# Left half of a row gather: one-hot products on TensorE replaced by indirect DMAs on GpSimd

### What does this kernel compute?

```python
def reference(x, ...):          # x: 1 x 2048 ids, 0 to 127; hidden size 512
    h = rms_norm(rms_norm(emb_table[x]) @ proj_weight.T)
    h = h + attention(layernorm(h))     # one head, 512 wide, over the 2048 tokens
    h = h + mixture(layernorm(h))       # 8 experts, top 2, inner width 704
    return h                            # 1 x 2048 x 512, float32

def mixture(x):
    ...
    for e in range(8):
        g, u = split(x @ w_gate_up[e].T)
        out = out + (silu(g) * u) @ w_down[e].T * comb[:, e:e + 1]
    return out
```

### What was edited?

The left 256 columns of the 128 rows are copied by ScalarE to SBUF and written to a DRAM tensor of 128 x 256 float32. GpSimd then issues 16 indirect DMAs, one for each block of 128 tokens: each reads 128 rows of 1 KB, chosen by the token's id, into the left half's staging space in SBUF. The ids for this arrive in a further load of 8 KB, and VectorE fixes negative ones with three small operations. SyncE stores the left half in four groups of four blocks, the first three ahead of all stores of the right half and the fourth ahead of the third of these. The products that gathered the left half and the copies of their banks are gone. The right half is gathered as before.

```diff
@@ -109,6 +109,7 @@
             "p (j d) -> p j d", j=TB) for n in range(2)]
+        left_rows = nc.dram_tensor("left_rows", (P, HW), F32).ap()
 
@@ -116,6 +117,8 @@
         ids_f = sb("ids_f", [TB, 2, P])
+        tokens_sb = sb("tokens_sb", [P, 2, TB], I32)
+        tokens_f = sb("tokens_f", [P, 2, TB])
         ids_b = sb("ids_b", [P, P], BF16)
@@ -145,7 +148,7 @@
 
-        row_hi, row_lo = (t[:, :, :].rearrange("p c v -> p (c v)") for t in (x2T_hi, x2T_lo))
+        row_hi, row_lo = (t[:, :, :].rearrange("p c v -> p (c v)")[:, 0:HW] for t in (x2T_hi, x2T_lo))
 
@@ -168,11 +171,9 @@
 
-        GATHERS = [(0, j, 2) for j in range(0, TB, 2)] + [(1, j, 2) for j in range(0, TB - 2, 2)] + [
-            (1, TB - 2, 1), (1, TB - 1, 1)]
-        LEFT = sum(n == 0 for n, _, _ in GATHERS)
-
-        STORES = [[0, 1], [2, 3], [4, 5], [6, 7], [8, 9], [10, 11], [12, 13], [14], [15, 16]]
+        GATHERS = [(j, 2) for j in range(0, TB - 2, 2)] + [(TB - 2, 1), (TB - 1, 1)]
+        STORES = [[0, 1], [2, 3], [4, 5], [6], [7, 8]]
+        GROUPS = 4
         assert TB == 16
@@ -224,16 +228,17 @@
 
-            n, j, blocks = GATHERS[i]
+            j, blocks = GATHERS[i]
             src = gather_bank[i % GATHER_BANKS][:, 0:blocks * HW].rearrange("p (j d) -> p j d", j=blocks)
             eng.wait_ge(gathered, i + 1)
-            eng.wait_ge(hi_done, DC * (UNITS - 2 + 2 * n))
-            eng.wait_ge(lo_done, DC * (UNITS - 2 + 2 * n))
+            eng.wait_ge(hi_done, DC * UNITS)
+            eng.wait_ge(lo_done, DC * UNITS)
             if done is even_out:
-                eng.activation(staged[n][:, j:j + blocks, :], src, ACT.Copy).then_inc(done, 1)
+                eng.activation(staged[1][:, j:j + blocks, :], src, ACT.Copy).then_inc(done, 1)
             else:
-                eng.tensor_copy(staged[n][:, j:j + blocks, :], src).then_inc(done, 1)
-
+                eng.tensor_copy(staged[1][:, j:j + blocks, :], src).then_inc(done, 1)
+
+        out_rows = out.rearrange("(p j) d -> p j d", j=TB)
         block = ctx.enter_context(nc.Block())
@@ -266,16 +272,24 @@
 
-            out_rows = out.rearrange("(p j) d -> p j d", j=TB)
+            def store_left(n):
+                blocks = slice(n * TB // GROUPS, (n + 1) * TB // GROUPS)
+                sp.wait_ge(left_in[n], 16 * TB // GROUPS)
+                sp.dma_start(out_rows[:, blocks, half_cols[0]], staged[0][:, blocks, :]).then_inc(left_stored, 16)
+
+            for n in range(GROUPS - 1):
+                store_left(n)
             for loads in STORES:
-
+                if loads is STORES[2]:
+                    store_left(GROUPS - 1)
                 if any(i % 2 == 0 for i in loads):
                     sp.wait_ge(even_out, loads[-1] // 2 + 1)
                 if any(i % 2 == 1 for i in loads):
                     sp.wait_ge(odd_out, (loads[-1] + 1) // 2)
-                n, a, _ = GATHERS[loads[0]]
-                b = GATHERS[loads[-1]][1] + GATHERS[loads[-1]][2]
-                sp.dma_start(out_rows[:, a:b, half_cols[n]], staged[n][:, a:b, :]).then_inc(stored, 16)
+                a = GATHERS[loads[0]][0]
+                b = sum(GATHERS[loads[-1]])
+                sp.dma_start(out_rows[:, a:b, half_cols[1]], staged[1][:, a:b, :]).then_inc(stored, 16)
+            sp.wait_ge(left_stored, 16 * GROUPS)
             sp.wait_ge(stored, 16 * len(STORES))
@@ -301,6 +315,15 @@
+
+            pool.wait_ge(tokens_fixed, 3)
+            pool.wait_ge(left_written, 16)
+            pool.wait_ge(hi_done, DC * (UNITS - 2))
+            pool.wait_ge(lo_done, DC * (UNITS - 2))
+            for j in range(TB):
+                pool.indirect_dma_start(staged[0][:, j, :], None, left_rows,
+                                        bass.IndirectOffsetOnAxis(tokens_sb[:, 1, j:j + 1], 0)).then_inc(
+                                            left_in[j * GROUPS // TB], 16)
 
@@ -408,14 +431,15 @@
                     act.wait_ge(unit_done, GATES + PAIRS)
-                    act.activation(row_hi[:, half_cols[0]], acc[0], ACT.Copy).then_inc(row_hi_ready, 1)
+                    act.wait_ge(h2_lo_ready, 1)
+                    act.activation(h2[:, half_cols[0]], acc[0], ACT.Copy).then_inc(left_ready, 1)
+                    act.wait_ge(left_ready, 1)
+                    act.dma_start(left_rows, h2[:, half_cols[0]]).then_inc(left_written, 16)
                 for k in range(DC):
                     split_hi(u, k)
-            for i in range(0, LEFT, 2):
-                copy_out(act, i, even_out)
             act.wait_ge(unit_done, UNITS)
-            act.activation(row_hi[:, half_cols[1]], acc[1], ACT.Copy).then_inc(row_hi_ready, 1)
-            for i in range(LEFT, len(GATHERS), 2):
+            act.activation(row_hi, acc[1], ACT.Copy).then_inc(row_hi_ready, 1)
+            for i in range(0, len(GATHERS), 2):
                 copy_out(act, i, even_out)
@@ -618,18 +642,20 @@
             for u in range(GATES + 2, UNITS):
-                if u == UNITS - 2:
-                    dve.wait_ge(row_hi_ready, 1)
-                    dve.tensor_tensor(row_lo[:, half_cols[0]], acc[0], row_hi[:, half_cols[0]].bitcast(F32),
-                                      ALU.subtract).then_inc(row_lo_ready, 1)
+                if u == GATES + 2:
+                    dve.wait_ge(tokens_in, 16)
+                    dve.tensor_scalar(tokens_f[:, 0], tokens_sb[:, 0], 0.0, float(P), ALU.is_lt,
+                                      ALU.mult).then_inc(tokens_fixed, 1)
+                    dve.wait_ge(tokens_fixed, 1)
+                    dve.tensor_tensor(tokens_f[:, 1], tokens_f[:, 0], tokens_sb[:, 0], ALU.add).then_inc(tokens_fixed, 1)
+                    dve.wait_ge(tokens_fixed, 2)
+                    dve.tensor_scalar(tokens_sb[:, 1], tokens_f[:, 1], 0.0, float(P - 1), ALU.max,
+                                      ALU.min).then_inc(tokens_fixed, 1)
                 for k in range(DC):
                     split_lo(u, k)
-            for i in range(1, LEFT, 2):
-                copy_out(dve, i, odd_out)
-            dve.wait_ge(row_hi_ready, 2)
-            dve.tensor_tensor(row_lo[:, half_cols[1]], acc[1], row_hi[:, half_cols[1]].bitcast(F32),
-                              ALU.subtract).then_inc(row_lo_ready, 1)
-            for i in range(LEFT + 1, len(GATHERS), 2):
+            dve.wait_ge(row_hi_ready, 1)
+            dve.tensor_tensor(row_lo, acc[1], row_hi.bitcast(F32), ALU.subtract).then_inc(row_lo_ready, 1)
+            for i in range(1, len(GATHERS), 2):
                 copy_out(dve, i, odd_out)
@@ -806,9 +832,9 @@
             def gather(i):
-                n, first, blocks = GATHERS[i]
-                pe.wait_ge(row_hi_ready, n + 1)
-                pe.wait_ge(row_lo_ready, n + 1)
+                first, blocks = GATHERS[i]
+                pe.wait_ge(row_hi_ready, 1)
+                pe.wait_ge(row_lo_ready, 1)
                 if i >= GATHER_BANKS:
@@ -831,13 +857,7 @@
                         turn_inter(GATES - 1)
-                if u == GATES + PAIRS:
-                    for i in range(GATHER_BANKS):
-                        gather(i)
-                if u == GATES + PAIRS + 1:
-                    for i in range(GATHER_BANKS, LEFT):
-                        gather(i)
-            for i in range(LEFT, len(GATHERS)):
+            for i in range(len(GATHERS)):
                 gather(i)
```

More of the change, by code:

```diff
@@ L34, with tower_program @@
 WARM_UP = 6
-def tower_program(nc, ids, embT, cols, rows, projT, wqkvT, woT, gate_up, down, out):
+def tower_program(nc, ids, tokens, embT, cols, rows, projT, wqkvT, woT, gate_up, down, out):
     T = out.shape[0]
@@ L216, in tower_program @@
         gathered, even_out, odd_out, stored = sem("gathered"), sem("even_out"), sem("odd_out"), sem("stored")
+        tokens_in, tokens_fixed = sem("tokens_in"), sem("tokens_fixed")
+        left_ready, left_written, left_stored = sem("left_ready"), sem("left_written"), sem("left_stored")
+        left_in = [sem(f"left_in{n}") for n in range(GROUPS)]
         def split_slot_free(eng, u):
@@ L248, in _ @@
             sp.dma_start(wo[:], woT).then_inc(wo_in, 16)
+            sp.dma_start(tokens_sb[:, 0], tokens).then_inc(tokens_in, 16)
             units = [gate_up.rearrange("e h p c g n -> (e h) p (c g n)")[u] for u in range(GATES)] + [
@@ L818, in gather @@
                         ins = pe.matmul(gather_bank[i % GATHER_BANKS][:, k * HW:(k + 1) * HW], onehot[:, token:token + P],
-                                        part[:, half_cols[n]], start=(part is row_hi), stop=(part is row_lo))
+                                        part, start=(part is row_hi), stop=(part is row_lo))
                 ins.then_inc(gathered, 1)
@@ L868 @@
         "ids": x.reshape(P, TB).T,
+        "tokens": x.reshape(P, TB),
         "embT": chunked(emb.T),
```

### What did one profiled run look like?

How to read it: one execution, slowest core, us unless ns; L and a number is a source line. 1 busy time by engine, 2 the same in 40 slices (tenths; PEclk the granted TensorE clock), 3 DMA queues, 4 the chain that set the end, 5 groups by cost and what they waited for, 6 DMA issues and landing times.

```text
span 148.8 us, 2561 instructions
## 1 busy us (share of the span) xinstructions
PE 139.7 (94%) x899; PEld 126.7 (85%) x901; DVE 121.7 (82%) x205; ACT 101.7 (68%) x170; POOL 3.4 (2%) x14
## 2 busy tenths in 40 slices
PE   7899999989999999999999999999999999999740
PEld 2635777847999999999999999999999999999630
DVE  2536999779999999999899999999999989910340
ACT  3151777778998898965989959979577858700430
POOL 2000020003000000000000000000000000000000
PEclk9999999999999999999999999999999999999996
DMA  4999999803689798998998998999999960096097
GB/s 161 382 425 425 439 394 433 360 29 103 285 294 376 260 369 342 297 371 345 273 385 342 344 391 303 338 385 309 322 345 336 400 260 6 3 333 232 0 301 262
DMA packets 8893, 44.49 MB, mean 299 GB/s; under 512 B 801, under 2 KB 4913, under 8 KB 5298
## 3 DMA queue, kind: packets, MB, share of 16 engines
q1 hardware_dynamic: 8592, 44.05, 79.1%
q10 hardware_dynamic: 290, 0.29, 0.6%
HBM read 40.14 MB, written 4.19 MB: 298 GB/s over the span
## 4 chain that ended last, share of the span: by engine, by line
PE 90%; DMA 3%; issue 1%; DVE 1%; ACTq 1%; ACT 0%; DVEq 0%
PE ps_gu L768 39%; PE ps_acc L803 11%; PE ps_x L803 11%; PE ps_gu L697 6%; PE ps_gu L818 4%; PE ps_x L664 4%; PE ps_t L779 3%; PE ps_gu L755 3%; DMA cols_sb<-cols 3%; PE ps_acc L647 1%; PE ps_t L818 1%; PE ps_acc L714 1%; PE ps_gu L714 1%; PE ps_gu L640 1%; PE ps_x L734 1%
## 5 line engine op out<-in xcount | busy, mean ns | idle before, releaser
L430 DVE TENSOR_TENSOR slot_lo<-raw,slot_hi 128x704 fp32r<-128x704 f32 x64 | 53.1, 886 | 0.0
L319 ACT ACTIVATE slot_hi<-raw 128x704 fp32r<-128x704 f32 x64 | 46.9, 787 | 4.5 <-DMA raw<-gate_up 4.3
L768 PE MATMUL ps_gu<-slot_hi,x1T_hi 128*128 128x352 f32 x120 | 39.8, 332 | 0.0
L768 PE MATMUL ps_gu<-slot_lo,x1T_hi 128*128 128x352 f32 x120 | 38.8, 324 | 0.0
L768 PE MATMUL ps_gu<-slot_hi,x1T_lo 128*128 128x352 f32 x120 | 38.8, 323 | 0.0
L321 ACT ACTIVATE slot_hi<-raw 128x768 fp32r<-128x768 f32 (+1 forms) x32 | 23.0, 783 | 7.5 <-DMA raw<-down 7.5
L434 DVE TENSOR_TENSOR slot_lo<-raw,slot_hi 128x768 fp32r<-128x768 f32 (+1 forms) x32 | 26.1, 888 | 0.8 <-ACT slot_hi L321 0.7
L768 PEld LDWEIGHTS ps_gu<-slot_lo,x1T_hi 128*128 128x128 f32 x120 | 22.6, 188 | 0.0
L768 PEld LDWEIGHTS ps_gu<-slot_hi,x1T_hi 128*128 128x128 f32 x120 | 22.6, 188 | 0.0
L768 PEld LDWEIGHTS ps_gu<-slot_hi,x1T_lo 128*128 128x128 f32 x120 | 22.6, 188 | 0.0
L803 PE MATMUL ps_acc<-slot_hi,interT_hi 128*128 128x256 f32 x44 | 12.6, 286 | 0.0
(11 more groups left out here) (160 smaller groups left out, 199.8 us busy)
## 6 DMA issues: line engine op xcount, KB each, us to landing
raw<-gate_up SPq DMA_DIRECT2D x16, 1408.0 KB, 8.2
raw<-down SPq DMA_DIRECT2D x8, 1408.0 KB, 8.8
out<-raw SPq DMA_DIRECT2D x7, 512.0 KB, 4.2
raw<-wqkvT SPq DMA_DIRECT2D x3, 1024.0 KB, 9.1
raw<-projT SPq DMA_DIRECT2D x2, 512.0 KB, 4.5
wo<-woT SPq DMA_DIRECT2D x1, 1024.0 KB, 13.1
out<-raw SPq DMA_DIRECT2D x2, 256.0 KB, 4.2
raw<-embT ACTq DMA_DIRECT2D x1, 256.0 KB, 2.7
```

The source lines that it names most:

```text
L319: act.activation(gate_part(slot_hi, u)[:, k, :, 0:HALF], gate_raw(u, k), ACT.Copy).then_inc(hi_done, 1)
L430: dve.tensor_tensor(gate_part(slot_lo, u)[:, k, :, 0:HALF], gate_raw(u, k), gate_part(slot_hi, u)[:, k, :, 0:HALF].bitcast(F32), ALU.subtr ...
L768: ins = pe.matmul(ps_gu[:, 2 * (u % 2) + g, 0:HALF], x[:, c], w[:, c, g, 0:HALF], start=(c == 0 and n == 0), stop=(c == DC - 1 and n == 2))
```

### What were the times without the change?

| What | Value |
|---|---|
| Median of 3 runs | 150.22 us (149.56 to 150.53) |
| Profiled execution | 150.59 us |
| Its span, first to last instruction | 148.8 us |
| Mean granted TensorE clock | 0.992 of full speed |
| PE, DVE, ACT, POOL busy | 94%, 82%, 68%, 2% of the span |
| HBM read, written | 40.14 MB, 4.19 MB |
| Last VectorE splits of down weights (L434) | start 121.89 us, 6.65 us long |
| ScalarE copy of the left rows (L411) | start 118.77 us, 0.36 us |

### Faster or slower?

The kernel now needs 4.3% more time.

The changed kernel took 158.37 us at the median of four runs (155.93 to 161.47), against 149.97 us (149.56 to 150.53) for the kernel before on the same chip. The ratio is 1.0433, with a 95% interval of 1.0341 to 1.0526. That ratio compares undisturbed runs alone, and leaves out the two longest of the four, one of which is the profiled execution (159.65 us, span 157.5 us); the undisturbed ones had spans of 153.7 and 155.1 us.

The account below looks back on a forecast made before the run. The prediction took TensorE's end and the stores to bound the tail, with GpSimd's gathers as an added second chain: span 129.2 + 16p, with p = 1.3 us 150.0 us, and time 151.5 us, range 147.0 to 158.0 us.

Parts of the forecast that it names:

- TensorE sets the pace before, and 4.0 us of one-hot products leave its chain: On TensorE: removing the left half's 32 products shortens its chain by 4.0 us; the right half's products end near 138.5 us.
- The stores then bound the tail, with a floor of 146.0 us of span when gathers are cheap: Stores at the end: 2.6 MB after 137.2 us; at 1.05 us or less per gather, time 147.4 us.
- GpSimd spends about 1.3 us on each gather: On GpSimd: assumed cost p of one indirect DMA, 1.3 us, an untested guess; 16 of them enter the span.
- break-even at 1.2 us: Cost p per indirect DMA on GpSimd at which the predicted span equals the 148.8 us of the kernel before.
- GpSimd starts near 121.5 us: Before the indirect DMAs: left rows copied by 119.13 us, then a 131 KB write of a little under 3.0 us.
- All gathers cost the same: On GpSimd: each of the 16 indirect DMAs costs the same p, giving the term 16p.
- The last gather lands about 2 us after GpSimd is through with it, and 5.7 us of stores and end follow: At the end: last landing near 123.5 + 16p, then 4.6 us for 1.57 MB of stores and 1.1 us to the end.
- the forecast's formula: Span of the changed kernel: 129.2 + 16p us, p being GpSimd's cost per indirect DMA, with a floor of 146.0 us.
- "slower": Outcome of the whole kernel being slower by over 1%: chance 0.52, against 0.34 for faster by over 1%.

### Why the direction was right and the time too low

The main cause: 16 indirect DMAs are issued one after another by GpSimd, 1.25 us apart, so in the profiled execution the left half is not in SBUF until 151.0 us of a span of 157.5 us, while TensorE and the copies are done by 139.1 us. With eight of the 16 gathers the kernel took 147.82 us, with none 147.44 us, with all of them 158.37 us (the kernel before: 149.56 to 150.00 us). With 16 gathers of half the rows it still took 156.62 us, so it is their number and not their bytes.

1. **TensorE sets the pace before, and 4.0 us of one-hot products leave its chain.** Right. The right rows were complete at 133.64 us instead of 137.94 us, 4.3 us earlier. In the kernel without the gathers they took 15.9 us from the completion of the left rows, where they had taken 19.8 us: 4.0 us less.

2. **The stores then bound the tail, with a floor of 146.0 us of span when gathers are cheap.** Right. With it the forecast had 147.4 us of time, and the medians were 147.44 us without gathers and 147.82 us with eight. The profiled spans of these two, 144.6 us, lie 1.4 us below the floor, but they are the shortest of four each (up to 146.2 and 146.5 us), and in both the left rows were complete at 116.25 us, 1.9 us earlier than in the kernel before. The last left group's 0.52 MB behind the right half's first stores takes 1.5 us of the 4 us back, so at best the change is worth about 2 us (147.44 against 149.56 us).

3. **GpSimd spends about 1.3 us on each gather; break-even at 1.2 us.** The guess was close: 0.95 + 0.30 = 1.25 us. It was no more than a guess ahead of the run, since no row of the kernel before priced it. The break-even was too generous, because the other terms of the sum were too small: with what they measured (below) it lies near 0.7 to 0.8 us, an estimate. The Trainium skill, in "DMA: Bandwidth & Descriptors", section "Anatomy of one DMA — SWDGE (gpsimd) path", puts about 2.0 us fixed on a DMA from GpSimd and says that completion makes up most of this fixed cost, and not setup. The trace agrees for one gather, which lands 2.7 us after its issue at the least while GpSimd is busy for 0.95 us of it; for 16 in a row what counts here is the 1.25 us that GpSimd needs for each.

4. **GpSimd starts near 121.5 us.** Too early by 2.3 us. The forecast leaves 2.4 us between the copy of the left rows and this start, for a write of 131 KB; the write took 4.7 us, with a 1.44 MB weight load issued ahead of it (114.37 us, landed at 122.64 us), and another 0.8 us passed before the first gather, while the copy came 0.9 us earlier than forecast. In six profiles with gathers this write landed 4.3 to 6.8 us after its issue, and the first gather began 0.74 to 0.84 us after the landing each time. The trace names a weight split as what ended GpSimd's wait. It was the write: GpSimd waits for all but the last eight splits, which were done at 120.64 us, and the gap behind the landing is steady.

5. **All gathers cost the same.** This step failed for the first ones. The first took 4.40 us in the profiled execution, 3.45 us too much. That is the only such gather on record: in the five other profiles the first gathers together cost 0.7 to 1.3 us more than as many later ones (1.88 and 1.20 us for the first two with the stores reordered). A gather issued at 107.8 us, ahead of the others, took 1.64 us and hardly cheapened them (1.71 and 1.43 us; the kernel took 158.43 us), so a cost of first use does not explain these. What the slow ones share is told in the last section.

6. **The last gather lands about 2 us after GpSimd is through with it, and 5.7 us of stores and end follow.** Too short by 1.8 and 0.8 us (the forecast counts the landing from 0.30 us behind the last gather). GpSimd was done at 146.94 us and the group was there at 151.00 us. From 146 to 150 us the DMA engines ran at 1.06 of a full share with stores issued from 143.77 us on, a left group and two right ones, 1.57 MB, which at 366 to 372 GB/s are 4.3 us. The gather's packets shared the engines with them. The Trainium skill states that sharing in "DMA: Bandwidth & Descriptors", section "Issuing engines are not separate DMA queues": DMAs of all issuing engines run on the same 16 DMA engines and interleave. The trace agrees: from 143 to 152 us packets of GpSimd's queue took 17.9% and those of the stores' queue 54.0% of the 16 engines' time.

The sum, for the profiled execution: 129.2 + 16 x 1.25 = 149.2 us by the forecast's formula; plus 2.3 (start), 3.4 (first gather), 1.8 (landing) and 0.8 (tail) is 157.5 us, the measured span. The 157.5 us hold for an execution of 159.65 us. With some 1.2 us for the first gathers, as in the other profiles, the same sum gives about 155.3 us, an estimate near the 153.7 and 155.1 us of the two shorter runs. Time was 2.15 us more than span there, against 1.5 us in the forecast. The forecast had the time at 151.5 us and a range up to 158.0 us; the median of 158.37 us lies just above it, two of the four runs (155.93 and 157.09 us) and the ratio's 156.5 us (1.0433 x 149.97) lie inside.

The direction was right with some luck. With the spacing as it was measured, the forecast's own formula gives 149.2 us of span, level with the 148.8 us before; what made the kernel clearly slower are the terms that it had too small. It had 1.5 us of loss where 6.5 to 8.4 us were measured, and held "slower" for little more than even (0.52). The start, the first gathers, the landing and the tail all erred to the same side; the price of a gather, 0.05 us too high, erred to the other.

The queue order played a second part. With all right stores ahead of the last three left groups the kernel took 154.16 us, still 3.2% slower than before. The wait at the head of SyncE's queue made the loss larger and did not make all of it. In that order the DMA engines were full from 138 to 148 us, and the last gather's rows came 4.8 us after GpSimd was through with it, so the full engines too hold back the end there; by how much is open.

### What carries over to other kernels?

Count the DMAs that GpSimd must issue in a row, multiply by their spacing, and lay that against the time between the moment when the source is ready and the moment when other work ends: here eight, which took 11.0 us, fit free of charge in the 12.8 us from the write's landing (122.3 us) to the right half's first store (135.1 us), and 16, which need 20 us or more, did not. Halving the rows in each changes nothing, so a split of the gather between GpSimd and the one-hot products is what the numbers point to; it was not tried. Where stores of two sources share one queue, a late source at its head holds back all that is ready behind it.

### What did the runs show of the hardware that was not expected?

- An indirect DMA of 128 rows of 1 KB takes GpSimd 0.95 us and one of 64 rows 0.90 us, each with 0.30 us to the next. From the two, a row costs about 0.7 ns ((946 - 903) / 64, from the medians), and some 0.86 us do not depend on the rows.
- Gathers that overlap VectorE's splits of weights (one tile minus another, both in SBUF) are slower as a rule, the others are not. VectorE's splits ended at 127.13 us in the changed kernel, and the gather then under way ended at 128.18 us after 4.40 us; they ended at 126.39 us in the reordered one, where the gather begun at 126.91 us was the first of 0.95 us; at 127.62 us with a gather ahead, first 0.95 us at 128.14 us; at 126.33 us with eight gathers, first 0.95 us at 126.86 us. No gather begun after the splits took more than 0.95 us. One that began 0.05 us ahead of a row of splits, in the kernel with both a gather ahead and the stores reordered, also took 0.95 us, and the next one 1.44 us. The Trainium skill, in "SBUF — State Buffer", section "Who interferes with whom", says that a VectorE instruction with two SBUF inputs contends with a GpSimd instruction that reads SBUF. The overlap agrees but for that one gather of 0.95 us; no run took the splits away, so the link is argued and not shown, and why the first gather was 4.40 us in one execution and 1.96 us or less in the others stays open.
- A write of 131 KB from SBUF to DRAM landed in 4.3 to 6.8 us in seven profiles, issued while a 1.44 MB load was in flight.
